# A routed feed-forward block on one core: another tie break, one fp16 slot product, and another order of weight loads and row stores

### Which function is being tuned?

```python
x = x + jnp.tanh(g_xattn[0]) * _L0_xattn_ref(_layernorm(x, axis=-1), ctx_2048, mask_BxS2_bk0)
x = x + jnp.tanh(g_ffn[0]) * _L0_ffn_ref(_layernorm(x, axis=-1), L0_ffn_router_w, L0_ffn_gate_w, ...)

# _L0_ffn_ref
route = jax.nn.sigmoid(x @ router_w)
max_ind = jnp.argmax(route, axis=1)
max_prob = jnp.take_along_axis(route, max_ind[:, None], axis=1)
for e in range(num_experts):
    mask = (max_ind == e)[:, None]
    h = jax.nn.silu(x @ gate_w[e]) * (x @ up_w[e])
    out = out + jnp.where(mask, h @ down_w[e], 0.0)
out = out * max_prob
```

### Which lines change?

The first of equal experts is found by a running count of equals (`among`) in place of numbers and a maximum. Slot numbers are one product in fp16 with the token's number, where there were two in bf16 (its place in the tile and the tile) and a sum; the gates' product keeps bf16, by a copy `b_hot_b` that ScalarE makes. Of expert 1's weights one is loaded before the last two row stores, one right behind them, and one after expert 0's gathers. In pairs 5 and 6 some steps of ScalarE, VectorE and GpSimd change places. More unused products are put in on TensorE, and SyncE waits for the last stores in GpSimd's place.

```diff
             load_expert(0)
             store_rows(0, 0, T1)
-            load_expert(1)
+            load_expert(1, (0,))
             store_rows(1, T1, T - 2)
             store_rows(2, T - 2, T)
+            load_expert(1, (1,))
             sp.wait_ge(gathered[0][NB - 1], 16)
+            load_expert(1, (2,))
             for e in range(RAW, E):
                 load_expert(e)
...
             overflow(sp, overflow_tiles(sp), first, over_tile)
+            for s in range(2):
+                sp.wait_ge(stored[s], 16 * NB * (E // 2))
...
             scatter(E - 1)
-            for s in range(2):
-                pool.wait_ge(stored[s], 16 * NB * (E // 2))
...
             for k in range(3, PAIRS):
                 weights(k)
+                if k == EARLY:
+                    rstd2(0, 0, T1)
                 if k + 3 < PAIRS:
                     rstd1(k + 3)
-                if k == EARLY:
-                    rstd2(0, 0, T1)
...
+                if k + 1 < PAIRS:
+                    evacuate_p(k)
                 if k == EARLY + 1:
                     exp_logits(0, 0, T1)
-                if k + 1 < PAIRS:
-                    evacuate_p(k)
...
             act.activation(sl[:, 0, 0:2], gates[:, :], ACT.Silu)
+            act.wait_ge(hot_ready, 2)
+            act.wait_ge(bhot_ready, 2)
+            act.activation(b_hot_b[:, :, :], b_hot[:, :, :], ACT.Copy).then_inc(bhot_copied, 1)
             split_hi(0, 2)
...
-            def number(t0, t1):
-
-                at = slice(t0, t1)
-                done(dve.tensor_tensor(route[:, at, :], route[:, at, :], numbers(t0, t1), ALU.mult))
-                return mark(dve.tensor_reduce(best[:, at], route[:, at, :], axis=AX.X, op=ALU.max))
+            def among(t0, t1):
+
+                in_row = lambda v: v.rearrange("p t e -> p (t e)")
+                return mark(dve.tensor_tensor_scan(in_row(among_e[:, t0:t1, :]), in_row(restart[:, 0:t1 - t0, :]),
+                                                   in_row(route[:, t0:t1, :]), 0.0, ALU.mult, ALU.add))
...
-                dve.tensor_tensor(onehot[n][:, :, :].rearrange("p e t -> p t e"), numbers(t0, t1),
-                                  tokens(best, t0, t1), ALU.is_equal).then_inc(onehot_ready, 1)
+                dve.scalar_tensor_tensor(onehot[n][:, :, :].rearrange("p e t -> p t e"), among_e[:, t0:t1, :], 1.0,
+                                         route[:, t0:t1, :], ALU.is_equal, ALU.mult).then_inc(onehot_ready, 1)
...
-                dve.tensor_scalar(a_val[:, at, 0, :], a_hot[:, at, :], in_tile[:, 0:1], None, ALU.mult)
-                dve.tensor_tensor(of_pairs(a_val[:, at, 1, :]), of_pairs(a_hot[:, at, :]),
-                                  by_token(tile_at2, t0, t1, BASE), ALU.mult).then_inc(hot_ready, 1)
+                dve.tensor_tensor(of_pairs(a_val[:, at, :]), of_pairs(a_hot[:, at, :]),
+                                  by_token(token2, t0, t1, BASE), ALU.mult).then_inc(hot_ready, 1)
...
                 maximum(k)
+                if k == EARLY + 2:
+                    dve.wait_ge(tables_ready, 1)
+                    dve.wait_ge(expz_done, 1)
+                    eq_at = smallest(0, T1)
                 if k > 0:
                     for t in range(2):
                         second(k - 1, t)
-                    if k == EARLY + 1:
-                        dve.wait_ge(tables_ready, 1)
-                        logits(0, 0, T1)
-                        offsets(0, 0, T1)
...
                 if k == EARLY + 1:
-                    dve.wait_ge(expz_done, 1)
-                    eq_at = smallest(0, T1)
+                    logits(0, 0, T1)
+                    offsets(0, 0, T1)
...
+            met(early_blocks)
+            blocks_valued(0, T1)
             met(positions(1, T1, T, ps_x[:, 0, :]))
...
-            done(dve.tensor_scalar(slot_part[:, :], ps_b[:, 0:BASE], float(TOK), None, ALU.add))
-            dve.tensor_tensor(slot_idx[:, 0:BASE], slot_part[:, :], ps_b[:, BASE:2 * BASE], ALU.add).then_inc(idx_ready, 1)
+            dve.tensor_scalar(slot_idx[:, 0:BASE], ps_b[:, 0:BASE], float(TOK), None, ALU.add).then_inc(idx_ready, 1)
...
             i.then_inc(wsum_done, 1)
+            busy(ps_s[1][:, :], 3)
             transpose_x(0)
...
             i.then_inc(valid_done, 1)
+            busy(ps_s[1][:, :], 2)
...
-            busy(pf_g[1][:, :], 14)
+            busy(pf_g[1][:, :], 20)
             late_ranks()
             busy(pf_g[1][:, :], 4)
             early_slots()
+            busy(pf_g[1][:, :], 3)
             late_slots()
             all_totals()
-            busy(pf_g[1][:, :], 6)
+            busy(pf_g[1][:, :], 10)
             slot_gates()
```

More of the change, by code:

```diff
@@ L154, in gated_block @@
         route = sb("route", [P, T, E])
-        best = sb("best", [P, T])
+        among_e = sb("among_e", [P, T, E])
+        restart = sb("restart", [P, max(T1, T - T1), E])
         parts = ((0, T1), (T1, T))
@@ L163, in gated_block @@
         minus_b = sb("minus_b", [P, T1])
-        minus_b2 = sb("minus_b2", [P, T, 2], BF16)
-        key2 = sb("key2", [P, T, 2], BF16)
+        minus_b2 = sb("minus_b2", [P, T, 2], F16)
+        key2 = sb("key2", [P, T, 2], F16)
         worst = sb("worst", [P, T])
         apart = sb("apart", [P, T1, P], F16)
-        b_hot = sb("b_hot", [P, T, P], BF16)
-        a_hot = sb("a_hot", [P, T, BASE], BF16)
-        a_val = sb("a_val", [P, T, 2, BASE], BF16)
+        b_hot = sb("b_hot", [P, T, P], F16)
+        b_hot_b = sb("b_hot_b", [P, T, P], BF16)
+        a_hot = sb("a_hot", [P, T, BASE], F16)
+        a_val = sb("a_val", [P, T, BASE], F16)
         gate = sb("gate", [P, T])
@@ L176, in gated_block @@
         slot_gate = sb("slot_gate", [P, BASE])
-        slot_part = sb("slot_part", [P, BASE])
         ones_f = sb("ones_f", [P, P])
@@ L183, in gated_block @@
         pick = sb("pick", [P, PAIRS, P], BF16)
-        rev8 = sb("rev8", [P, E])
         far_b = sb("far_b", [P, E], BF16)
@@ L188, in gated_block @@
         tile_at = sb("tile_at", [P, T])
-        tile_at2 = sb("tile_at2", [P, T, 2], BF16)
-        iota_n = sb("iota_n", [P, P], BF16)
-        iota_a = sb("iota_a", [P, E, NB], BF16)
+        token2 = sb("token2", [P, T, 2], F16)
+        iota_n = sb("iota_n", [P, P], F16)
+        iota_a = sb("iota_a", [P, E, NB], F16)
         iota_p = sb("iota_p", [P, P], F16)
@@ L255, in gated_block @@
         (mean2_done, rstd2_ready, z_ready, expz_done, rows_ready, onehot_ready, cum_ready, rank_done, near_ready,
-         bhot_ready, hot_ready, slots_done, idx_ready, gates_split, gates_hot, gates_done, gates_ready, total_done,
+         bhot_ready, bhot_copied, hot_ready, slots_done, idx_ready, gates_split, gates_hot, gates_done, gates_ready, total_done,
          used_ready, warm_ready) = sems(
             "mean2_done", "rstd2_ready", "z_ready", "expz_done", "rows_ready", "onehot_ready", "cum_ready",
-            "rank_done", "near_ready", "bhot_ready", "hot_ready", "slots_done", "idx_ready", "gates_split", "gates_hot",
+            "rank_done", "near_ready", "bhot_ready", "bhot_copied", "hot_ready", "slots_done", "idx_ready", "gates_split", "gates_hot",
             "gates_done", "gates_ready", "total_done", "used_ready", "warm_ready")
@@ L304, in load_ctx, with load_expert @@
                 sp.dma_start(ctx_sb[:, k % RC, :, E:E + D], ctx_v[:, 2 * k:2 * k + 2, :]).then_inc(ctx_in[k], 16)
-            def load_expert(e):
-                for m in range(3):
+            def load_expert(e, which=(0, 1, 2)):
+                for m in which:
                     wait(sp, wlo_ready, 3 * (e - RAW) + m + 1)
@@ L377, in _ @@
             pool.memset(later_b[:, :], -1.0)
+            pool.memset(restart[:, :, :], 1.0)
             steps.done(pool.memset(keep[:, :, :], 1.0))
@@ L384, in _ @@
                                base=0, pattern=[[0, E], [1, T1]], channel_multiplier=0)
-            pool.iota(rev8[:, :], [[-1, E]], base=E, channel_multiplier=0, **loose)
+            pool.affine_select(out=restart[:, :, :], in_=restart[:, :, :], compare_op=ALU.not_equal, fill=0.0,
+                               base=0, pattern=[[0, max(T1, T - T1)], [1, E]], channel_multiplier=0)
             def rstd1(k):
@@ L417, in _ @@
             pool.iota(tile_at[:, :], [[P, T]], base=P - TOK, channel_multiplier=0, **loose)
-            pool.iota(tile_at2[:, :, :], [[P, T], [0, 2]], base=P - TOK, channel_multiplier=0, **loose)
+            pool.iota(token2[:, :, :], [[P, T], [0, 2]], base=-TOK, channel_multiplier=1, **loose)
             steps.done(pool.iota(thr[:, :], [[P, T]], base=2 * P, channel_multiplier=0, **loose))
@@ L749, in _ @@
             twice = lambda v, t0, t1: v[:, t0:t1].unsqueeze(2).to_broadcast([P, t1 - t0, 2])
-            numbers = lambda t0, t1: rev8[:, :].unsqueeze(1).to_broadcast([P, t1 - t0, E])
             def in_pairs(v, t0, t1, n):
@@ L790, in positions, with keys @@
                                              ALU.subtract).then_inc(near_ready, 1)
```

(50 more changed lines are left out.)

### What did one profiled run look like?

One profiled execution on the slowest core, in us unless ns is written; L12 is line 12 of the kernel. 1 busy time (PEld: TensorE's weight loads), 2 busy tenths in 40 slices (PEclk: granted clock), 3 DMA queues, 4 the chain that ended last, 5 costly groups with the idle time before them and its releaser, 6 DMA issues.

```text
span 164.8 us, 3158 instructions
## 1 busy us (share of the span) xinstructions
PE 143.5 (87%) x1047; PEld 126.0 (76%) x1047; DVE 110.4 (67%) x291; ACT 94.5 (57%) x221; POOL 74.5 (45%) x119
## 2 busy tenths in 40 slices
PE   7699999898489489979999999999999999998700
PEld 2588999784144169979999999999989989988700
DVE  1638999698879623687596696695695885885300
ACT  3628887648790344585576567559549648624000
POOL 7954474504204774005826717807717624033420
PEclk9879999999957999999999999999999999999995
DMA  4895876699960197038258257266365201002110
GB/s 114 253 324 159 229 227 169 238 278 262 365 207 17 55 262 250 0 130 285 70 195 285 63 186 262 80 219 217 121 200 193 69 1 53 4 0 68 37 41 0
DMA packets 21893, 25.48 MB, mean 155 GB/s; under 512 B 2378, under 2 KB 16722, under 8 KB 21872
## 3 DMA queue, kind: packets, MB, share of 16 engines
q1 hardware_dynamic: 19376, 20.99, 40.5%
q0 software_dynamic: 2048, 4.22, 8.3%
q10 hardware_dynamic: 448, 0.02, 0.2%
HBM read 21.27 MB, written 4.47 MB: 156 GB/s over the span
## 4 chain that ended last, share of the span: by engine, by line
DVE 27%; ACT 19%; issue 18%; PE 16%; DMA 10%; POOL 5%; POOLq 0%; ACTq 0%; DVEq 0%
ACT w_hi L611 8%; DVE h L919 8%; DVE w_lo L898 6%; DVE yo L938 5%; ACT hT_hi L642 5%; DMA xg<-rows_by_token,slot_idx 4%; DMA rows_by_token<-row 4%; PE ps_s L1050 4%; PE ps_w L1035 3%; ACT fxT_hi L631 3%; PE pf_u L1219 2%; PE ps_r L1083 2%; DMA row<-in_x 2%; PE ps_x L1026 2%; POOL xg L454 2%
## 5 line engine op out<-in xcount | busy, mean ns | idle before, releaser
L464 POOL DMA_INDIRECT out<-yo,slot_idx x24 | 23.3, 970 | 47.9 <-DVE yo L938 42.8
L454 POOL DMA_INDIRECT xg<-rows_by_token,slot_idx x24 | 28.2, 1174 | 15.9 <-issue 15.9
L898 DVE TENSOR_TENSOR w_lo<-w_raw,w_hi 128x1024 fp32r<-128x1024 f32 x24 | 28.7, 1223 | 6.8 <-ACT w_hi L611 6.8
L642 ACT ACTIVATE hT_hi<-h 128x288 fp32r<-128x288 f32 x32 | 14.2, 444 | 28.4 <-DVE h L919 27.1
L1238 PE MATMUL pf_y<-w_hi,hT_hi 128*128 128x256 f32 x92 | 26.6, 289 | 1.2 <-DVE hT_lo L924 1.2
L924 DVE TENSOR_TENSOR hT_lo<-h,hT_hi 128x288 fp32r<-128x288 f32 x32 | 14.7, 459 | 17.9 <-ACT hT_hi L642 17.9
L1241 PE MATMUL pf_y<-w_hi,hT_lo 128*128 128x256 f32 x92 | 25.8, 280 | 0.0
L1240 PE MATMUL pf_y<-w_lo,hT_hi 128*128 128x256 f32 x92 | 25.8, 280 | 0.0
L611 ACT ACTIVATE w_hi<-w_raw 128x1024 fp32r<-128x1024 f32 x24 | 24.4, 1050 | 0.0
L1219 PE MATMUL pf_u<-fxT_hi,w_hi 128*128 128x288 f32 x64 | 19.7, 308 | 0.8
L1219 PE MATMUL pf_g<-fxT_hi,w_hi 128*128 128x288 f32 x64 | 19.8, 309 | 0.2
(11 more groups left out here) (184 smaller groups left out, 301.8 us busy)
## 6 DMA issues: line engine op xcount, KB each, us to landing
w_raw<-in_gate_w SPq DMA_DIRECT2D x8, 512.0 KB, 3.5
w_raw<-in_up_w SPq DMA_DIRECT2D x8, 512.0 KB, 4.1
w_raw<-in_down_w SPq DMA_DIRECT2D x8, 512.0 KB, 5.0
row<-in_x SPq DMA_DIRECT2D x8, 256.0 KB, 3.6
ctxT<-in_ctx_t SPq DMA_DIRECT2D x16, 128.0 KB, 3.3
ctx_sb<-in_ctx SPq DMA_DIRECT2D x8, 256.0 KB, 3.5
rows_by_token<-row SPq DMA_DIRECT2D x1, 1032.0 KB, 11.8
rows_by_token<-row SPq DMA_DIRECT2D x1, 774.0 KB, 7.9
```

The source lines that it names most:

```text
L454: pool.indirect_dma_start(xg[0:n, e % 3, b, :], None, table, bass.IndirectOffsetOnAxis(ap=slot_idx[0:n, at:at + 1], axis=0), bounds_check= ...
L464: pool.indirect_dma_start(out_v, bass.IndirectOffsetOnAxis(ap=slot_idx[0:n, at:at + 1], axis=0), yo[0:n, e % 2, b, :], None, bounds_check= ...
L642: act.activation(hT_hi[:, n % KI, 0:CAP], h[:, n % 2, :], ACT.Copy).then_inc(hhi_ready, 1)
L898: dve.tensor_tensor(w_lo[:, s, m, :], w_raw[:, e % RAW, m, :], w_hi[:, s, m, :].bitcast(F32), ALU.subtract).then_inc(wlo_ready, 1)
```

### How long did it take before?

| what | value |
|---|---|
| median of 3 runs | 168.29 us |
| the profiled execution | 166.54 us |
| its span | 164.8 us |
| TensorE busy | 143.5 us (87%) |
| VectorE busy | 110.4 us (67%) |
| ScalarE busy | 94.5 us (57%) |
| GpSimd busy | 74.5 us (45%) |
| DMA | 25.48 MB, mean 155 GB/s |

### What happened to the run time?

Run time went down by 2.8%.

The kernel takes 163.33 us (median of 6 runs, 161.36 to 165.79), against 168.27 us before (6 runs, 166.95 to 169.31). The ratio is 0.9721, with a 95% interval of 0.9654 to 0.9787: 4.7 us less, between 3.6 and 5.8 (168.27 times one minus the ratio).

The account below looks back on a forecast made before the run. Routing bounds the kernel: gathers wait for the row stores. First gather up to 1.9 us earlier, less 1.4 us for more loads, leaves 0.5 us, plus perhaps 0.5 us from three smaller items: 167.2 us, range 165.8 to 168.5.

Parts of the forecast that it names:

- the price of the end: End of the kernel, SyncE waiting for the last stores instead of GpSimd: part of perhaps 0.5 us shared by three items.
- the reordered pairs: Steps changing places in pairs 5 and 6: part of perhaps 0.5 us gained, shared with two other items.
- the filled clock: Added unused products that keep TensorE busy: part of perhaps 0.5 us gained, shared with two other items.
- The gain of the first gather: Routing: stores land near 47.6 us, slot numbers ready near 48.4, so the first gather starts up to 1.9 us earlier.
- The larger burst: Weight loads behind the gathers: 0.5 MB more of expert 1's down weights, costing 1.4 us at 381 GB/s.
- the wait that was named: TensorE's wait ending at 73.09 us, reached by the chain from expert 1's second block, which lands at 64.65.

### Why was the prediction wrong?

The prediction was 167.2 us, with a range of 165.8 to 168.5 us. The direction was right and the size was not: 163.33 us, 4.7 us less.

- **The step that failed is the price of the end.** The prediction gave the reordered pairs, the filled clock and the end, where SyncE waits instead of GpSimd, "perhaps 0.5 us" together. GpSimd's closing drain takes 4.0 us by itself, and in the kernel before it stood behind GpSimd's wait for the last stores, so that the kernel ended 4.4 us after they had landed. With only that wait moved to SyncE, the kernel took 166.15 us against 168.52: 2.4 us less (1.7 to 3.2), half of the whole outcome. In four profiles with SyncE's wait the end came 2.1 to 2.5 us after the landing, and 2.7 us in the changed kernel; in three with GpSimd's wait it came 4.4 us after. With the wait put back into GpSimd in the changed kernel, 2.2 us (0.3 to 4.1) of its 4.7 us were left.
- **The gain of the first gather was right in its mechanism and nearly in size.** It was to start up to 1.9 us earlier, gated by the later of the stores' landing and the slot numbers. (The prediction's words put expert 1's loads behind the stores; they stood before them on SyncE, issued from 31.87 us on, and its sum has it so.) It started 2.45 us earlier: 0.25 us from the earlier stages and 2.20 us between the second row store and the gather. The 2.20 us is one pair of profiles. In three profiles with the old order of loads this stretch is 9.03 to 9.95 us, in three with the whole of the new front 7.57 to 8.24: 1.6 us between the means. In the changed kernel the slot numbers and the last store came at the same moment (47.85 and 47.86 us), but in the two other profiles with that front the store came 0.6 and 0.7 us later, so that mostly the stores still set the gather. With the order of the weight loads put back alone it was 9.95 us, and the kernel took 2.9 us less than before in place of 4.7.
- **The larger burst was priced too high, and in the changed kernel the wait that was named does not hold the chain.** The change was to put 0.5 MB more into the burst behind the gathers, so that expert 1's second block would land later, for 1.4 us. That block landed 6.0 to 7.1 us after its issue in three profiles with 1.5 MB in the burst, and 5.5 to 6.9 us in five with 2 MB: no sign of 1.4 us. "DMA: Bandwidth & Descriptors" of the Trainium skill, in "Queues, rings and completion order", says that each DMA engine takes turns between the queues it has work for, a packet at a time; by that rule a gather in GpSimd's queue is not behind all of SyncE's loads, and the landings agree. From the first gather to the last scatter it was 105.57 us after and 105.55 before, but this equality is luck: before, the chain of waits ran there through that block, and after, through expert 0's products at a granted clock of 0.50, 1.0 us longer than at 1.00 in the same kernel without the added unused products. In three pairs of profiles that differ in the order of the loads alone, the new order made this stretch 0.07, 0.99 and 1.07 us longer, so something between nothing and 1.1 us was given back.
- **The reordered pairs were undersized.** They had a share of 0.5 us. The stretch from VectorE's maximum over the fifth pair's scores to the second row store was 17.02 us in all four profiled kernels with the order of before and 16.10 us in all four with the new one: 0.92 us. The trace before has the row for it, a wait of 1.6 us of VectorE for GpSimd's roots in pair 5. No run changed this order by itself.
- **The filled clock is not needed for the outcome.** With the added unused products taken out again the kernel still took 5.3 us less than before (4.6 to 6.1), and the slot numbers came as early after the row store (6.46 us against 6.49).

The main cause, then, is two waits. About half is GpSimd's wait for the last stores, which held back its drain of 4.0 us; the drain now runs beside the stores (2.4 us by the run that changed nothing else). The other half is the front, shown in the traces by stretches: about 1.6 us to the first gather, which needs the loads behind the stores and the shorter way to the slot numbers together, and 0.92 us from the order in pairs 5 and 6, less up to 1.1 us that is lost again behind the gathers. These add up to 3.8 to 4.9 us (an estimate from the numbers above) against 4.7 measured. What stays open is whether the new order of the loads itself gives time back behind the gathers, for which one profile of each kernel is too little, and the exact split of the front by time: the order of the loads alone measured 0.8 us (-0.1 to 1.7), and the order of the loads with SyncE's wait 1.7 us (0.5 to 3.0).

### What carries over to other kernels?

Read the end of the trace like any other stage: which engine closes last, with what, and whether something it waits for could be waited for elsewhere. An engine that has a long closing step should not be the one that waits for the last stores. Where a stage waits for two things, move both, and take the later of the two as its gate; one alone gives only the distance to the other.

### What did the runs show of the hardware that was not expected?

GpSimd's drain took 3,995 ns in each of the three profiles whose GpSimd had waited for the scatters' landing first, and 5,099 to 6,082 ns where it began before the landing; it then ended 1.9 to 2.5 us after SyncE saw the stores. It seems to wait for the scatters itself; that was not tried.

The start differs between executions by TensorE's clock. The fifth pair's maximum came at 24.59 to 28.69 us in these eight profiles. In the kernels before and after, the two earliest (24.59 and 25.26), the 8 score products of pair 1 took 1.19 us; in the six others (25.43 to 28.69) they took 2.02 to 2.05 us. In three of these six the granted clock was 0.50 (1.2 GHz) then; for the other three the profile gives no clock so early. One of them is the kernel before with SyncE's wait, which is the same program up to its end:

```profile
14.93 2.02 PE L1050 MATMUL ps_s<-ctxT,xcT 128*128 128x136 f32 x8
```

That execution was 4 us later at the fifth maximum and came to the first gather at 54.63 us. So one profile's absolute times are compared with another's only from a common mark.

The added unused products moved a fall of the clock and did not remove it. In the five profiles without them the granted clock was 0.50 in the routing, from 44.8 to 50.2 us on, and 1.00 (2.4 GHz) again for expert 0's products. In the three with them it was 1.00 through the routing and 0.50 in the first products of expert 0, in the kernel after from 56.6 to 60.0 us. TensorE had been busy for 2.46 of the 4 us from 52 to 56 there. At the low clock each of these products took 440 ns in place of 290, and in the kernel after they stand on the chain of waits. From the first of them to the transposes behind them it is 7.61 us in the kernel after:

```profile
57.49 0.36 PE pf_g L1236
...
65.10 0.66 PE pf_x L1228 x6
```

and 6.62 us in the kernel after with the added products taken out, where they ran at a granted clock of 1.00:

```profile
60.62 0.40 PE pf_g L1233
...
67.24 0.66 PE pf_x L1225 x6
```

So these products took 1.0 us longer at the low clock, and the stretch from the first gather to the last scatter is 105.57 us against 104.92. The time of that kernel does not tell this gain from nothing (164.19 us against 163.33; ratios to the kernel before 0.9683 and 0.9721, with intervals that overlap).
